# Gathered tables as three bf16 pieces, aggregation in bf16 matmuls with 48 selection columns

### What is the reference?

```python
def _gcn_conv(x, W, b, src, dst, n):
    h = x @ W
    deg = segment_sum(ones, dst, n)
    dinv = where(deg > 0, rsqrt(deg), 0.0)
    msgs = h[src] * (dinv[src] * dinv[dst])[:, None]
    return segment_sum(msgs, dst, n) + b
# first network, on h = relu(layernorm(x)); src, dst with one self loop per node
h = h @ W_pre + b_pre
h = relu(_gcn_conv(h, W1, b1, src, dst, n))
h = relu(_gcn_conv(h, W2, b2, src, dst, n))
x = x + h @ W_post + b_post
# second network, on h = relu(layernorm(x)); 4 heads of 64
xt = (h @ weight).reshape(n, 4, 64)
alpha = softmax(leaky_relu(sum(xt[src] * attn_l) + sum(xt[dst] * attn_r)), over heads)
out = x + broadcast(sum over heads(alpha[:n] * xt[dst[:n]]))
```

### Which lines change?

A table row of 256 fp32 values is stored as 768 bf16 values: high, middle and low piece, each the bf16 of what the ones before it leave, which sum to the fp32 value. The gathers fetch such rows. The aggregation multiplies each piece by `sel` in bf16 and sums all of them in fp32 PSUM. The window of node columns of a group shrinks from 80 to 48, `sel` is bf16, and the transposition of a table tile becomes a sum of three products with a bf16 identity. The order of the first pass moves the transposition (`turn`) one group later.

```diff
-WIN = 80
+WIN = 48
+PIECES = 3
...
-    tab1 = nc.dram_tensor("tab1", (NP, D), F32).ap()
-    tab2 = nc.dram_tensor("tab2", (NP, D), F32).ap()
+    PW = PIECES * D
+    tab1 = nc.dram_tensor("tab1", (NP, PW), BF16).ap()
+    tab2 = nc.dram_tensor("tab2", (NP, PW), BF16).ap()
...
-        G = sb("G", [P, RING * CPH, D])
-        sel = sb("sel", [P, RING * CPH, WIN])
+        G = sb("G", [P, RING * CPH, PW], BF16)
+        sel = sb("sel", [P, RING, WIN, CPH], BF16)
...
# ScalarE, table of the first pass
-                        act.activation(tab[:, n // FB, n % FB, :], tsb[:, n % 2, :], ACT.Copy,
-                                       scale=dinv[:, bass.ds(i * (2 * FB) + n, 1)]).then_inc(p_tab, 1)
+                        act.activation(tab[:, n // FB, n % FB, 0:D], tsb[:, n % 4, :], ACT.Copy,
+                                       scale=dinv[:, bass.ds(i * (2 * FB) + n, 1)]).then_inc(p_hi, 1)
+                    if m >= 3:
+                        n = m - 3
+                        act.wait_ge(p_rest, done + n + 1)
+                        act.copy(tab[:, n // FB, n % FB, D:2 * D], tsb[:, n % 4, :]).then_inc(p_mid, 1)
...
# VectorE, table of the first pass
+                        rest(tsb[:, n % 4, :], tsb[:, n % 4, :], done + n, tab[:, n // FB, n % FB, 0:D], p_rest)
...
+                        dve.tensor_tensor(tab[:, n // FB, n % FB, 2 * D:PW], tsb[:, n % 4, :],
+                                          tab[:, n // FB, n % FB, D:2 * D], ALU.subtract).then_inc(p_tab, 1)
...
# the helpers
+            def rest(to, of, t, hi, last):
+                dve.scalar_tensor_tensor(out=to, in0=of, scalar=dinv[:, bass.ds(t, 1)], in1=hi,
+                                         op0=ALU.mult, op1=ALU.subtract).then_inc(last, 1)
+            def unsplit(to, of, last):
+                for k in range(KH):
+                    for p in range(PIECES):
+                        ins = pe.matmul(to[:, k * P:(k + 1) * P], of(p * D + k * P), ident_b[:, :],
+                                        start=(p == 0), stop=(p == PIECES - 1))
+                ins.then_inc(last, 1)
...
# TensorE, one group of a pass
-                    for j in range(first, first + CPG):
-                        ins = pe.matmul(agg[g % 2][:, k * WIN:(k + 1) * WIN],
-                                        G[:, j, k * P:(k + 1) * P], sel[:, j, :],
-                                        start=(j == first), stop=(j == first + CPG - 1))
+                    for j in range(CPG):
+                        for p in range(PIECES):
+                            o = p * D + k * P
+                            ins = pe.matmul(agg[g % 2][:, k * WIN:(k + 1) * WIN], G[:, first + j, o:o + P],
+                                            sel[:, s, :, g % HALF * CPG + j],
+                                            start=(j + p == 0), stop=(j == CPG - 1 and p == PIECES - 1))
...
# VectorE, selection of one half
-                dve.tensor_tensor(to[:, s * CPH:(s + 1) * CPH, :],
-                                  rel[:, bass.ds(i * CPI + q * CPH, CPH)].unsqueeze(2).to_broadcast([P, CPH, WIN]),
-                                  iota[:, 0:WIN].unsqueeze(1).to_broadcast([P, CPH, WIN]),
-                                  ALU.is_equal).then_inc(last, 1)
+                dve.tensor_tensor(to[:, s, :, :],
+                                  rel[:, bass.ds(i * CPI + q * CPH, CPH)].unsqueeze(1).to_broadcast([P, WIN, CPH]),
+                                  iotab[:, 0:WIN, :], ALU.is_equal).then_inc(last, 1)
```

More of the change, by code:

```diff
@@ L81, in build_gnn @@
         fdst = sb("fdst", [P, TILES], I32)
-        rel = sb("rel", [P, CHUNKS + CPI])
+        rel = sb("rel", [P, CHUNKS + CPI], BF16)
         base_i = sb("base_i", [1, GROUPS], I32)
@@ L86, in build_gnn @@
         ident = sb("ident", [P, P])
+        ident_b = sb("ident_b", [P, P], BF16)
         ones = sb("ones", [P, P])
@@ L89, in build_gnn @@
         dinv = sb("dinv", [P, TILES])
-        G = sb("G", [P, RING * CPH, D])
-        sel = sb("sel", [P, RING * CPH, WIN])
-        selb = sel[:, :, :].rearrange("p j w -> p (j w)")[:, 0:RING * CPH * DWIN // 2].bitcast(BF16)\
+        G = sb("G", [P, RING * CPH, PW], BF16)
+        GF = RING * CPH * PW // 2
+        Gf = G[:, :, :].rearrange("p j d -> p (j d)").bitcast(F32)
+        sel = sb("sel", [P, RING, WIN, CPH], BF16)
+        self_ = sel[:, :, :, :].rearrange("p s w j -> p (s w j)")[:, 0:2 * FB * WIN]\
+            .rearrange("p (f w) -> p f w", w=WIN)
+        selb = Gf[:, GF - RING * CPH * DWIN // 2:GF].bitcast(BF16)\
             .rearrange("p (s w j) -> p s w j", s=RING, j=CPH)
@@ L109, in build_gnn @@
         hT = sb("hT", [P, 2, KH, P])
-        tsb = sb("tsb", [P, 2, D])
-        tab = sb("tab", [P, 2, FB, D])
+        tsb = sb("tsb", [P, 4, D])
+        tab = Gf[:, 0:2 * FB * PW // 2].bitcast(BF16).rearrange("p (b f d) -> p b f d", b=2, f=FB)
+        tabs = sb("tabs", [P, PW], BF16)
         drow = sb("drow", [P, P])
@@ L125, in build_gnn @@
         flag_i = sb("flag_i", [1, 1], I32)
-        Gf = G[:, :, :].rearrange("p j d -> p (j d)")
         xg = Gf[:, 0:2 * FB * XW].rearrange("p (q f w) -> p q f w", q=2, f=FB)
         win = Gf[0:WIN, 2 * FB * XW:4 * FB * XW].rearrange("p (q f w) -> p q f w", q=2, f=FB)
-        assert 2 * WIN >= DWIN and 4 * FB * XW <= RING * CPH * D and CPG <= FB <= 2 * CPG and 2 * FB <= RING * CPH
+        wt = Gf[:, 4 * FB * XW:4 * FB * XW + FB * D].rearrange("p (f d) -> p f d", f=FB)
+        att = Gf[:, 4 * FB * XW + FB * D:4 * FB * XW + FB * (D + DH)].rearrange("p (f d) -> p f d", f=FB)
+        assert 4 * FB * XW + FB * (D + DH) <= GF and CPG <= FB <= 2 * CPG and 2 * FB <= RING * CPH
         ob = xin
         selT = [[a[0:WIN, :, :].rearrange("p k d -> p (k d)") for a in pair] for pair in ((W2s, Wp), (Wc, Wx))]
-        wt = tab[:, 0, :, :]
-        att = tab[:, 1, :, 0:DH]
         lg = sb("lg", [P, 2, FB, HEADS])
@@ L163, in build_gnn @@
         fsum = misc[:, 8 * D + 8 + 2 * CHUNKS + 2 * GROUPS:8 * D + 16 + 2 * CHUNKS + 2 * GROUPS]
-        assert 2 * KH * D + 8 * D + 16 + 2 * CHUNKS + 2 * GROUPS <= RING * CPH * D
+        assert 2 * KH * D + 8 * D + 16 + 2 * CHUNKS + 2 * GROUPS <= GF - RING * CPH * DWIN // 2
         deg = acc[0:1, 1, :]
@@ L215, in build_gnn @@
         p_t = sem("p_t")
+        p_hi = sem("p_hi")
+        p_rest = sem("p_rest")
+        p_mid = sem("p_mid")
         p_tab = sem("p_tab")
@@ L228, in build_gnn @@
         c_a = sem("c_a")
+        c1_hi = sem("c1_hi")
+        c1_rest = sem("c1_rest")
+        c1_mid = sem("c1_mid")
         c1_tab = sem("c1_tab")
@@ L371, in _ @@
                 sp.wait_ge(c1_tab, t + 1)
-                sp.dma_start(tab2[cols(t), :], tab[:, 0, 0, :]).then_inc(c1_w, 16)
+                sp.dma_start(tab2[cols(t), :], tabs[:, :]).then_inc(c1_w, 16)
             sp.wait_ge(c_tmp, TILES)
@@ L375, in _ @@
             sp.wait_ge(c1_tab, TILES)
-            sp.dma_start(tab2[cols(TILES - 1), :], tab[:, 0, 0, :]).then_inc(c1_w, 16)
+            sp.dma_start(tab2[cols(TILES - 1), :], tabs[:, :]).then_inc(c1_w, 16)
             sp.dma_start(xin[:, 0, 0, :], x[0:P, :]).then_inc(c2_x, 16)
@@ L484, in _ @@
                 pool.wait_ge(p_w[q], 16 * (BATCHES // 2))
+            pool.wait_ge(p_tT, TILES)
             with pool.If(bad == 0):
@@ L524, in sequence @@
                 done = i * (2 * FB)
-                for m in range(2 * FB + 2):
+                for m in range(2 * FB + 3):
                     if m == 5:
@@ L535, in sequence @@
                                  pT[(m - 1) % 2][:, 0:D]).then_inc(p_hTc, 1)
-                    if m >= 2:
+                    if 2 <= m <= 2 * FB + 1:
                         n = m - 2
@@ L572, in tile_rest @@
                     act.wait_ge(c_a, T + 1)
-                    act.activation(tab[:, 0, 0, :], pA[0][:, 0:D], ACT.Copy,
-                                   scale=dinv[:, bass.ds(t, 1)]).then_inc(c1_tab, 1)
+                    act.activation(tabs[:, 0:D], pA[0][:, 0:D], ACT.Copy,
+                                   scale=dinv[:, bass.ds(t, 1)]).then_inc(c1_hi, 1)
+                    act.wait_ge(c1_rest, t + 1)
+                    act.copy(tabs[:, D:2 * D], tsb[:, 0, :]).then_inc(c1_mid, 1)
                     act.wait_ge(c1_tT, t + 1)
@@ L738, in sequence @@
                 done = i * (2 * FB)
-                for m in range(2 * FB + 2):
+                for m in range(2 * FB + 4):
                     if m < 2 * FB:
@@ L746, in sequence @@
                         dense(pA[q], lambda k: hT[:, q, k, :], Wc[:, :, :], p_a)
-                    if m >= 2:
-                        n = m - 2
+                    if m >= 4:
+                        n = m - 4
                         pe.wait_ge(p_tab, done + n + 1)
-                        transposes(agg[n % 2], lambda k: tab[:, n // FB, n % FB, k * P:(k + 1) * P], p_tT)
+                        unsplit(agg[n % 2], lambda o: tab[:, n // FB, n % FB, o:o + P], p_tT)
             pe.wait_ge(s_wcc, 1)
@@ L764, in turn @@
```

(49 more changed lines are left out.)

### Where does the old version spend its time?

One profiled execution on the slowest core, in us unless ns is written; L12 is line 12 of the kernel. 1 busy time (PEld: TensorE's weight loads), 2 busy tenths in 40 slices (PEclk: granted clock), 3 DMA queues, 4 the chain that ended last, 5 costly groups with the idle time before them and its releaser, 6 DMA issues.

```text
span 5291.6 us, 55086 instructions
## 1 busy us (share of the span) xinstructions
PE 3426.9 (65%) x16806; PEld 3083.9 (58%) x16806; DVE 1319.1 (25%) x3762; ACT 552.9 (10%) x1459; POOL 3138.8 (59%) x3236
## 2 busy tenths in 40 slices
PE   7986566565565556555564767667666676676666
PEld 5754555555555555555554666666666666666654
DVE  6564111111111111111111222222222222222238
ACT  0054000000000000000000000000000000010023
POOL 1002666666666666666656666666666666666646
PEclk6588566666666666666665555655656556655665
DMA  1023333333333333333323444434434444444424
GB/s 39 0 98 113 96 99 98 98 101 99 97 101 99 98 100 99 99 97 101 99 84 97 104 102 105 104 102 105 103 103 105 104 103 104 103 104 103 103 71 132
DMA packets 291531, 512.47 MB, mean 97 GB/s; under 512 B 78405, under 2 KB 191449, under 8 KB 291481
## 3 DMA queue, kind: packets, MB, share of 16 engines
q0 software_dynamic: 153184, 410.14, 29.1%
q1 hardware_dynamic: 138298, 101.84, 6.6%
HBM read 459.89 MB, written 51.84 MB: 97 GB/s over the span
## 4 chain that ended last, share of the span: by engine, by line
another core or an unknown queue 52%; PE 17%; issue 14%; DVE 11%; DVEq 3%; ACT 1%; SPq 1%; DMA 0%; ACTq 0%
PE agg L788 9%; PE agg L727 4%; PE pA L681 3%; DVE acc L1176 3%; DVE sel L994 2%; DVE stats L953 1%; DVEq L1001 1%; DVEq L1176 1%; DVE xin L1084 1%; PE pT L675 1%; DVE acc L1096 0%; DVE tsb L1094 0%; DVE tab L1141 0%; DVE mv L956 0%
## 5 line engine op out<-in xcount | busy, mean ns | idle before, releaser
L467 POOL DMA_INDIRECT G<-tab,idx x3126 | 3006.0, 962 | 2044.5 <-issue 1354.7
L788 PE MATMUL agg<-sel,G 128*128 128x80 f32 x12544 | 2399.6, 372 | 1366.2 <-DVE acc L1176 1123.7
L788 PEld LDWEIGHTS agg<-sel,G 128*128 128x128 f32 x12544 | 2369.9, 287 | 1475.6 <-DVE acc L1176 1158.7
L1176 DVE TENSOR_TENSOR acc<-acc,agg 128x160 f32 x784 | 251.7, 321 | 3456.2 <-remote 2772.3
L994 DVE TENSOR_TENSOR sel<-rel,iota 128x640 f32<-128x640 f32 x396 | 326.6, 826 | 41.6 <-issue 35.8
L681 PE MATMUL pA<-Wp,xin 128*128 128x256 f32 x392 | 166.0, 567 | 235.6 <-ACT xin L565 235.6
L681 PEld LDWEIGHTS pA<-Wp,xin 128*128 128x128 f32 x392 | 98.0, 276 | 260.5 <-ACT xin L565 247.5
L681 PE MATMUL pX<-Wx,hT 128*128 128x264 f32 x392 | 202.1, 670 | 57.9 <-issue 43.2
L727 PE MATMUL agg<-sel,ones_b 128*1 128x80 bf16 x1568 | 224.9, 322 | 5.4 <-DVE sel L1009 5.4
L681 PE MATMUL pA<-W2s,xin 128*128 128x256 f32 x392 | 191.2, 643 | 18.6 <-ACT xin L565 18.6
L727 PEld LDWEIGHTS agg<-sel,ones_b 128*1 128x1 bf16 x1568 | 162.0, 103 | 68.6 <-DVEq L1015 6.1
(11 more groups left out here) (147 smaller groups left out, 1630.3 us busy)
## 6 DMA issues: line engine op xcount, KB each, us to landing
G<-tab,idx POOLq DMA_INDIRECT x3126
xtab<-xin SPq DMA_DIRECT2D x98, 130.0 KB
tab<-tab SPq DMA_DIRECT2D x14, 896.0 KB, 4.1
dbc<-drows SPq DMA_DIRECT2D x196, 64.0 KB
tab<-tab SPq DMA_DIRECT2D x98, 128.0 KB
xin<-in_x_dram SPq DMA_DIRECT2D x97, 128.0 KB
xin<-in_x_dram SPq DMA_DIRECT2D x13, 896.0 KB, 5.1
out_dram<-xin SPq DMA_DIRECT2D x13, 896.0 KB
```

What stands on the lines that cost most here:

```text
L467: return pool.indirect_dma_start(out=to, out_offset=None, in_=table, in_offset=bass.IndirectOffsetOnAxis(ap=index, axis=0))
L788: ins = pe.matmul(agg[g % 2][:, k * WIN:(k + 1) * WIN], G[:, j, k * P:(k + 1) * P], sel[:, j, :], start=(j == first), stop=(j == first + C ...
L1176: dve.tensor_tensor(acc[:, :, bass.ds(at[g], WIN)], acc[:, :, bass.ds(at[g], WIN)], agg[g % 2][:, 0:KH * WIN].rearrange("p (k n) -> p k n" ...
```

### How fast was the old version?

| what | value |
|---|---|
| median of 3 runs | 5293.85 us (5290.23 to 5295.25) |
| profiled execution | 5293.43 us, span 5291.6 us |
| busy TensorE, weight loads | 3426.9 us (65%), 3083.9 us (58%) |
| busy VectorE, ScalarE, GpSimd | 1319.1 us (25%), 552.9 us (10%), 3138.8 us (59%) |
| mean granted TensorE clock | 0.613 |
| gathers of table rows | 3126 issues, 0.962 us each |
| a VectorE pass of 128x256 fp32 (`xin<-acc,dbc`) | 0.425 us |
| chain that ended last | 52% another core or an unknown queue, 17% TensorE, 14% issue, 11% VectorE |

### What was expected?

It took GpSimd's row fetches, with one buffer wait of about 3.3 us per iteration, to set the pace of the two aggregation passes, not matmuls. 5294 + 30 + 40 - 25 gave about 5340 us, range 4720 to 5480; slower 0.52.

### What happened to the run time?

New time over old: 1.0224, so slower.

| | before | after |
|---|---|---|
| median | 5291.93 us (5289.09 to 5295.25, 8 runs) | 5411.04 us (5406.69 to 5413.54, 8 runs) |
| after over before | | 1.0224, 95% interval 1.0213 to 1.0236 |
| first gather of a table row | 490.2 us | 540.7 us |
| first gather of the second pass | 2782.5 us | 2876.1 us |
| first gather of the attention stage | 5116.7 us | 5235.6 us |

Subtracting these times from one another says where the 117.7 us between the two ends went: 50.5 us in what lies ahead of the first gather, 43.1 us (2335.4 less 2292.3) in the first pass with the turn to the second, 25.3 us (2359.5 less 2334.2) in the second pass, and -1.2 us in the attention stage.

A forecast was written before the change was run, and what follows sets the result against it.

The forecast's parts named there:

- Making the first table: Ahead of the first pass: two more VectorE passes per tile, 83 us over 98 tiles, half hidden, so +40 us.
- Larger gathers: In both aggregation passes: bytes grow by half, can lengthen landing and pause, half a microsecond in some iterations, about +30 us.
- TensorE, forecast at nothing: In both passes: 16 fp32 passes per group, 3.1 us, become 24 bf16 ones, 3.4 us or somewhat less; next to no gain.
- Relief on VectorE and smaller attention windows: VectorE's shorter selection and addition, and narrower windows in the last stage, return some 25 us.
- The other side: Both passes: the pause vanishes with bf16 groups, 16 gathers take 20.0 us, 630 us less, near 4710 us; faster overall: 0.40.

### Why was the prediction right in its direction and much too small?

The direction and the range (4720 to 5480 us) held; the likeliest time, 5340 us, was 71 us short of 5411 us: it forecast 46 us more, and 119 us came. Four terms made the sum.

**Making the first table, forecast at +40 us by two more VectorE passes per tile, half hidden: right, slightly small.** The first gather came 50.5 us later, 540.7 against 490.2 us. With the split left out there alone, its passes and the two pipeline steps that they need, the first gather came 43.8 us earlier and the kernel took 5364.5 us. VectorE went from 67% to 85% busy in that stretch (340 to 480 us), TensorE and ScalarE did not rise.

**Larger gathers, forecast at +30 us by a later landing: wrong.** With rows of 1024 bytes as before, and the 24 matmuls kept, the kernel took 5408.3 us, against 5411.0 us with rows of 1536 bytes, and the ratios to the kernel before are 1.0225 and 1.0224. Half as many bytes again, a DMA share of 0.51 and not 0.35, cost nothing that stands clear of the noise.

**TensorE, forecast at nothing: this is the step that failed.** I read from the two passes, 58% and 70% busy at the same pace, that TensorE's load doesn't make a buffer late, and set 3.1 us of fp32 passes for a group against 3.4 us or less of bf16 matmuls. The busy time indeed fell, and the gathers got slower all the same: from its first to its last gather the first pass took 2296.6 against 2263.4 us and the second 2311.9 against 2281.5 us, 63.5 us more. What the busy time left out is that TensorE stopped: in the 1000 us from 1500 us on its aggregation matmuls were idle for 265.1 us, nearly all of it with nothing that the profile shows them waiting for. In such a stream the number of matmuls costs more than their length. The kernel took 5286.4 us with 8 bf16 matmuls for a group, 5351.3 us with 16 and 5411.0 us with 24, which is 8 more for 60 to 65 us. The change went from 16 recorded fp32 passes to 24 bf16 matmuls. From the first gather to the attention stage the two passes took 4626.5 us before, 4637.4 us with 16 bf16 matmuls and 4694.9 us with 24. That a recorded fp32 pass counts as one bf16 matmul is read from these near-equal times; no run varied it alone.

With 24 matmuls of double the columns TensorE's busy time rose from 549 to 823 us in 1000 us, and the first pass still had 679 gathers in them: the stops went, from 265.1 to 2.8 us, as the busy time came. So the added length cost little where it filled stops. Behind the last gathers, where there are none, it cost in full: of the 34 us that the kernel became longer, 29.7 us lie in the two stretches from the last gather of a pass to the next stage. Over the whole kernel 1320 us more of busy time (4556.5 against 3236.8 us) cost 34 us in this way, and the 786 us more between 16 and 24 matmuls for a group (3236.8 against 2451.0 us) cost 60 us.

The lower clock alone doesn't make the passes slow: with 8 matmuls for a group it was at the lower level too, 0.50, and the passes took 4567 us, less than the 4627 us of the kernel before at 0.59 to 0.62.

The Trainium skill, "TensorE: Matmul & The Clock Gate", section "Weight-path perf modes", has weights of 128 columns that are not fp32 loaded by a faster way; the mean weight load here fell from 287 to 124 ns, which agrees. The passes did not get shorter for it.

**Relief on VectorE and smaller attention windows, forecast at -25 us: wrong.** VectorE's selection went from 826 to 366 ns and its addition from 321 to 255 ns, but VectorE had been waiting: ahead of the additions 2.8 ms before and 2.9 ms after the change for something that the profile can't name. The attention stage took 173.7 us against 174.9 us.

**Left out of the sum: the turn between the passes.** The last tiles of the second table now go through high, rest, middle and low one behind the other, and GpSimd stands still for 37.9 us and not 28.0 us, +10 us. With 8 matmuls for a group and the same split it was 32.8 us, so about half of the 10 us is again the matmuls. The end of the second pass gave back 5 us. So 50.5 + 63.5 + 10.0 - 5.1 - 1.2 = 117.7 us, all that the profile has.

**The other side, both passes at GpSimd's 20.0 us, near 4710 us: it did not come, and not for want of less TensorE work.** Even with 8 matmuls for a group, TensorE a quarter busy, 16 gathers took 22.96 us, and GpSimd waited for a buffer 53 times in the 43 iterations of 1000 us, 2.6 us on average.

The slower time therefore has two main causes: 44 us for splitting the first table ahead of the first pass, shown by leaving the split out, and about 60 us for 8 more matmuls in each of 784 groups, shown by taking 8 away from the changed kernel.

What stays open is why TensorE stops, and so why the number matters. The matmuls of the changed kernel stop, mostly for 0.3 to 1.2 us at a time, with nothing that they wait for in the profile. The gathers have to do with it: behind the last gather of the first pass 48 matmuls ran in 4.35 us without a stop, three times. But it isn't the issue of a gather as such. A whole group of 24 ran in 2.25 us while GpSimd issued gathers, and with 1.8 us of fills put into GpSimd after every 8 gathers the stops took 298.8 us and not 261.3 us in 1000 us; the time changed by 7.6 us only, as the fills took the place of waits for a buffer. A TensorE that is supplied with instructions slowly while gathers are in flight would fit: doubled columns, 173 to 175 ns for each matmul in place of some 90 ns, left 2.8 us of stops in 1000 us. That is argued, not shown. The Trainium skill, "Runtime: NRT & Kernel Launch", section "Instruction fetch mechanics", says that an engine's sequencer fetches its next instructions over a DMA queue of its own during execution, mostly hidden. The trace speaks against such fetches as the cause: from 1520 to 1700 us TensorE stopped 95 times ahead of these matmuls, 55.3 us in all, and not one packet of an instruction queue was recorded.

### What carries over to other kernels?

When a wait is released by something that the profile can't name, a low busy share of the engine behind it doesn't prove that its work is free: vary the number of its instructions and their length apart. Here 8 more matmuls for a group, 786 us of busy time, cost 60 us, and double the columns in the same matmuls, 1320 us of busy time, cost 34 us. Then look where the idle time of the engine went, since that is what the added length had been put into. A replacement of one fp32 product by three bf16 ones should be counted in instructions as well as in time. And count the preparation of the new format: splitting the first table's 98 tiles took 44 us that nothing gave back.

### What was not expected of the hardware?

- While indirect gathers were in flight, TensorE's stream of bf16 matmuls came in handfuls 0.7 us apart, though a group of 24 takes 2.25 us undisturbed. With double the columns such stops took 2.8 us of 1000 us, and the fp32 trace showed full groups and late signals.
- Half as many gathered bytes again, 145 against 101 GB/s at a DMA share of 0.51 against 0.35, made a difference of 3 us in 5411 us. GpSimd's own time for a gather did not grow either, 0.948 against 0.962 us.
- 1.8 us of fills in GpSimd after every 8 gathers, some 700 us in all, made the kernel 7.6 us longer.
